# A four-layer graph network on eight cores: memsets first, conv2 split in four, degrees on ScalarE, ten heads biased by GpSimd

### What is the reference?

```python
def _L0_gnn_ref(x, adj, W_t, b_t, W_h, theta):
    in_degrees = jnp.sum(adj, axis=-1)
    norm = jnp.power(in_degrees + 1e-06, -0.5)[..., None]
    f_hom = jnp.einsum('bnd,de->bne', x, theta) * norm
    f_hom = jnp.einsum('bnm,bmd->bnd', adj, f_hom) * norm
    f_het = jnp.einsum('bnd,de->bne', x, W_h)
    gate = jax.nn.sigmoid(jnp.einsum('bnd,de->bne', x, W_t) + b_t)
    return jax.nn.elu(gate * f_hom + (1.0 - gate) * f_het)
def _L1_gnn_ref(x, adj, eps, W1, b1, W2, b2):
    h = (1.0 + eps) * x + jnp.einsum('bnm,bmd->bnd', adj, x)
    return jax.nn.relu(h @ W1 + b1) @ W2 + b2
def _L2_gnn_ref(x, ...):
    # x_conv: 1x1 conv, batch norm, relu, 17-tap conv2, batch norm, + x, relu
    # x_nmp: exp(-squared distance) * adj, times relu(x @ w_msg.T + b_msg)
    # then a GRU cell of [x_conv, x_nmp] with state x
    ...
def _L3_gnn_ref(h, edge, adj_mask, W_q, W_k, W_v, W_e, W_o):
    # 8 heads of 16
    scores = einsum(q, k) / math.sqrt(HD) + einsum('bij,h->bhij', edge, W_e[:, 0])
    scores = jnp.where(adj_mask[:, None], scores, -jnp.inf)
    attn = jax.nn.softmax(scores, axis=-1)
    return einsum(attn, v) @ W_o.T
# x is (32, 256, 128), adj is (32, 256, 256), all float32
x = _layernorm(x + _L0_gnn_ref(x, adj, ...))
x = _layernorm(x + _L1_gnn_ref(x, adj, ...))
x = _layernorm(x + _L2_gnn_ref(x, adj, ...))   # mask = adj
x = _layernorm(x + _L3_gnn_ref(x, adj, adj, ...))
```

### Which lines change?

1. VectorE's memsets become a function of their own, `clear`, and run first; the rest of its setup (`fold_norms`) and `setup_edges` run later.
2. The degree sum moves from VectorE (one reduction for each graph) to ScalarE (two copies for each graph with an accumulated sum). GpSimd takes the first graph's root before the batch-norm roots.
3. The high and low parts of conv2 are made in four pieces in place of two. The convolution is still done in two halves of taps, of 8 and 9 in place of 9 and 8.
4. The ten last heads (6 and 7 of graph 2, all of graph 3) are not seeded. GpSimd computes `edge` = mask - w_e * adj in two instructions, and VectorE's shift adds `edge` in place of the mask. Their first score matmul starts the bank, and the two primings of graph 3 are gone.
5. The orders of all four engines are changed.

```diff
+EDGED = tuple((a, h) for a in (BATCH - 2, BATCH - 1) for h in range(HEADS) if (a, h) >= (BATCH - 2, HEADS - 2))
-TAP_HALVES = [range(0, TAPS // 2 + 1), range(TAPS // 2 + 1, TAPS)]
-CONV2_PARTS = [slice(taps.start * D, taps.stop * D) for taps in TAP_HALVES]
+TAP_PARTS = [range(0, 4), range(4, 8), range(8, 12), range(12, TAPS)]
+TAP_HALVES = [range(0, 8), range(8, TAPS)]
+CONV2_PARTS = [slice(taps.start * D, taps.stop * D) for taps in TAP_PARTS]
...
+        edge = sb("edge", [P, len(EDGED), T * N])
...
+            def edge_bias(a, h):
+
+                place = EDGED.index((a, h))
+                if place == 0:
+                    pool.wait_ge(ready["minus_we"], 1)
+                pool.wait_ge(loaded["adj"][a], 16)
+                pool.wait_ge(ready["mask"], a + 1)
+                pool.tensor_scalar(edge[:, place], adj_in[:, a].rearrange("p t m -> p (t m)"), minus_we[:, h:h + 1], 1.0,
+                                   ALU.mult, ALU.mult).then_inc(ready["edge_part"], 1)
+                pool.wait_ge(ready["edge_part"], place + 1)
+                pool.tensor_tensor(edge[:, place], edge[:, place], mask[:, a % 2], ALU.add).then_inc(ready["edge"], 1)
...
             setup()
+            degree_norm(0)
             batch_norm_roots()
-            degree_norm(0)
+            degree_norm(1)
             layer_norm(0, 0)
-            degree_norm(1)
             degree_norm(2)
             residual_bias(0)
             layer_norm(0, 1)
             layer_norm(1, 0)
+            split_conv2(0)
+            split_conv2(1)
+            split_conv2(2)
+            degree_norm(3)
             residual_bias(1)
-            split_conv2(0)
-            degree_norm(3)
-            split_conv2(1)
+            split_conv2(3)
             layer_norm(1, 1)
...
             layer_norm(2, 1)
+            edge_bias(2, 6)
+            edge_bias(2, 7)
             layer_norm(1, 3)
...
             layer_norm(2, 3)
+            edge_bias(3, 0)
+            edge_bias(3, 1)
             layer_norm(3, 1)
+            edge_bias(3, 2)
+            edge_bias(3, 3)
+            edge_bias(3, 4)
+            edge_bias(3, 5)
+            edge_bias(3, 6)
+            edge_bias(3, 7)
             layer_norm(3, 2)
...
+            def degree(g):
+                act.wait_ge(loaded["adj"][g], 16)
+                wait(act, "deg", T * g)
+                for t in range(T):
+                    act.activation(adj_copy[:, t], adj_in[:, g, t], ACT.Copy, accum_out=deg[:, g, t:t + 1]).then_inc(ready["deg"], 1)
...
-            def degree(g):
-                dve.wait_ge(loaded["adj"][g], 16)
-                dve.tensor_reduce(deg[:, g], adj_in[:, g], AX_X, ALU.add).then_inc(ready["deg"], 1)
...
             def shift(a, h):
 
-                dve.wait_ge(ready["mask"], a + 1)
+                if (a, h) in EDGED:
+                    dve.wait_ge(ready["edge"], EDGED.index((a, h)) + 1)
+                    bias = edge[:, EDGED.index((a, h))]
+                else:
+                    dve.wait_ge(ready["mask"], a + 1)
+                    bias = mask[:, a % 2]
...
-            degree(0)
+            clear()
             front_het(0, 0)
-            setup()
             front_het(0, 1)
-            setup_edges()
+            masks(0)
             front_mix(0)
             front_relu(0)
             front_elu(0)
-            degree(1)
-            degree(2)
+            front_het(1, 0)
             front_norm(0)
-            front_het(1, 0)
             front_het(1, 1)
+            fold_norms()
             gin_sum(0)
...
-                pe.wait_ge(ready["seeded"], HEADS * a + 2 * pair + 2)
+                seeded = (a, 2 * pair) not in EDGED
+                if seeded:
+                    pe.wait_ge(ready["seeded"], HEADS * a + 2 * pair + 2)
+                else:
+                    wait(pe, "shifted", freed(a, pair))
...
-                                             start=False, stop=k is k_lo, tile_position=(ROWS * (h % GH), 0),
-                                             skip_group_check=True)
+                                             start=not seeded and k is k_hi, stop=k is k_lo, tile_position=(ROWS * (h % GH), 0),
+                                             skip_group_check=seeded)
...
-            prime_layer()
```

More of the change, by code:

```diff
@@ L194, in score_bank, with freed, seeds_before @@
             return (score + [la, lc])[h % 4] if a == BATCH - 1 else score[h % 2]
-        def freed(a, h):
-            return T * (HEADS * a + h - (3 if a == BATCH - 1 and h >= 4 else 1))
+        def freed(a, pair):
+            return T * (HEADS * a + 2 * pair - (2 if a == BATCH - 1 else 0))
         def turn_bank(a, h):
             return lb if a == BATCH - 1 and h % 2 else turned
+        def seeds_before(a, h):
+            return sum((b, k) not in EDGED for b in range(a + 1) for k in range(HEADS) if (b, k) < (a, h))
         def kept(a, h):
@@ L496, in seed @@
                     act.wait_ge(ready["k_lo"], a + 1)
[L497 to L500, removed]
+                wait(act, "shifted", T * (HEADS * a + h - 1))
                 act.wait_ge(loaded["adj"][a], 16)
@@ L527, in keep_oT @@
                 act.activation(oT_all[:], att[:, 0:N], ACT.Copy).then_inc(ready["oT_all"], 1)
+            degree(0)
             front_hom(0)
@@ L534, in _ @@
             front_exp(0)
+            degree(1)
             front_less1(1)
             front_hom(1)
+            front_gate(1)
+            degree(2)
             keep_x1T(0)
-            front_gate(1)
+            hidden(0)
             front_exp(1)
-            hidden(0)
+            front_less1(2)
+            split_weights()
             front_hom(2)
-            split_weights()
-            front_less1(2)
+            front_gate(2)
             split_conv2(0)
             split_conv2(1)
+            split_conv2(2)
             keep_x2T(0)
+            degree(3)
             keep_x1T(1)
             conv1_out(0)
-            front_less1(3)
-            front_gate(2)
+            split_conv2(3)
+            squares(0)
             hidden(1)
-            squares(0)
-            messages(0)
             round_factors(0)
-            front_hom(3)
             front_exp(2)
             nearness(0)
+            front_hom(3)
+            messages(0)
             conv_out(0)
             round_nmpT(0)
-            seed(0, 0)
+            front_gate(3)
             reset_gate(0)
-            front_gate(3)
             keep_x2T(1)
@@ L567, in _ @@
             squares(1)
+            front_less1(3)
+            round_factors(1)
             keep_x3T(0)
-            round_factors(1)
-            front_exp(3)
-            messages(1)
+            seed(0, 0)
             round_keys(0)
@@ L574, in _ @@
             seed(0, 1)
+            messages(1)
             nearness(1)
+            front_exp(3)
             keep_values(0)
@@ L638, in _ @@
             squares(3)
+            round_factors(3)
+            exponentials(1, 4)
             seed(1, 6)
-            exponentials(1, 4)
-            round_factors(3)
             seed(1, 7)
-            messages(3)
[L644 to L651, removed]
+            exponentials(1, 5)
+            keep_turned(1, 4)
+            nearness(3)
+            keep_x3T(2)
+            exponentials(1, 6)
+            seed(2, 0)
+            keep_turned(1, 5)
+            round_keys(2)
+            messages(3)
             round_queries(2)
             seed(2, 1)
+            exponentials(1, 7)
             conv_out(3)
+            keep_turned(1, 6)
             round_nmpT(3)
-            keep_turned(1, 6)
-            exponentials(1, 7)
-            exponentials(2, 0)
             seed(2, 2)
             seed(2, 3)
+            exponentials(2, 0)
             reset_gate(3)
             exponentials(2, 1)
+            candidate(3)
             keep_sums(1)
-            candidate(3)
-            keep_turned(2, 0)
             seed(2, 4)
             update_gate(3)
+            keep_turned(2, 0)
             seed(2, 5)
@@ L1009, in _ @@
             front_het(2, 1)
+            gin_norm(0)
+            split_weights(0)
             front_norm(1)
-            split_weights(0)
-            gin_norm(0)
             split_weights(1)
-            split_weights(2)
             split_x2T(0)
+            front_het(3, 0)
             gin_sum(1)
-            degree(3)
+            embeddings(0)
             front_mix(2)
             split_c1(0)
+            front_relu(2)
+            split_factors(0)
+            front_elu(2)
             message_bias(0)
-            embeddings(0)
-            front_het(3, 0)
-            split_factors(0)
             gin_out(1)
-            front_relu(2)
             keep_near(0)
             conv_residual(0)
-            gin_norm(1)
             front_het(3, 1)
@@ L1031, in _ @@
             split_nmpT(0)
-            front_elu(2)
+            gin_norm(1)
+            split_weights(2)
             half_state(0)
@@ L1069, in _ @@
             gru_difference(1)
+            embeddings(2)
```

(110 more changed lines are left out.)

166 lines of the change are left out of this document (75 added, 91 removed).

### What did one profiled run look like?

The page is one execution under the profiler, slowest core; times in us unless marked ns, Lnnn a source line. Parts: engine busy times, 40 slices in busy tenths (PEclk is TensorE's granted clock), DMA queues, the critical chain, the costliest instruction groups (busy, mean ns, idle before and its releaser), DMA issues.

```text
span 164.1 us, 3063 instructions; the slowest of 8 cores (160.7 to 164.1 us)
## 1 busy us (share of the span) xinstructions
PE 134.1 (82%) x1011; PEld 112.2 (68%) x1011; DVE 120.9 (74%) x397; ACT 110.4 (67%) x244; POOL 31.5 (19%) x58
## 2 busy tenths in 40 slices
PE   0745785496998999999999999999999698699740
PEld 0251662486997998886997888999777565478420
DVE  0379489949878898888967768987879957656641
ACT  0132349144648287999977997989999789977400
POOL 0221707508024210041400002140010400000202
PEclk9999699879999999999999999999999879956996
DMA  4999970000000000000000000001000000100001
GB/s 99 273 290 295 313 250 4 0 0 4 0 0 2 4 0 0 2 4 0 0 0 4 0 0 8 2 0 32 4 0 0 0 6 0 32 0 0 8 30 32
DMA packets 5664, 6.96 MB, mean 42 GB/s; under 512 B 400, under 2 KB 5264, under 8 KB 5520
## 3 DMA queue, kind: packets, MB, share of 16 engines
q1 hardware_dynamic: 5648, 6.77, 13.9%
HBM read 6.24 MB, written 0.52 MB: 41 GB/s over the span
## 4 chain that ended last, share of the span: by engine, by line
PE 63%; DVE 15%; ACT 10%; issue 5%; DMA 3%; POOL 1%; SPq 1%; POOLq 0%; DVEq 0%; ACTq 0%
PE layer_bank_b L1263 13%; PE turn_bank L1400 7%; PE score_bank L1380 5%; PE att_bank L1417 5%; PE turn_bank L1198 3%; DMA consts<-in_packed 3%; PE node_bank L1213 3%; PE node_bank L1179 3%; DVE x L768 3%; ACT weights L510 3%; PE node_bank L1228 2%; PE layer_bank_a L1294 2%; ACT weightsT L518 2%; DVE c_lo L859 2%; PE node_bank L1331 2%
## 5 line engine op out<-in xcount | busy, mean ns | idle before, releaser
L510 ACT ACTIVATE weights<-weights,lowest 128x256 f32<-128x256 f32 x64 | 28.1, 502 | 0.3 <-DVE lowest L957 0.2
L957 DVE CUSTOM_DVE_ANT_0 weights<-score_bank,mask 128x256 f32<-128x256 f32 x56 | 20.6, 420 | 3.7 <-PE score_bank L1380 2.5
L282 POOL TENSOR_SCALAR var_eps<-moments 128x2 f32<-128x2 f32 x16 | 3.6, 223 | 89.6 <-DVE moments L763 89.6
L1400 PE MATMUL turn_bank<-consts,weights 128*128 128x128 f32 x112 | 18.9, 295 | 1.7 <-ACT weightsT L518 1.2
L502 ACT ACTIVATE score_bank<-adj_in,minus_we 128x512 f32<-128x512 f32 x28 | 19.0, 688 | 0.4 <-issue 0.2
L1400 PEld LDWEIGHTS turn_bank<-consts,weights 128*128 128x128 f32 x112 | 13.4, 149 | 5.8 <-issue 2.8
L518 ACT ACTIVATE weightsT<-turn_bank 128x512 f32<-128x512 f32 x20 | 11.9, 593 | 5.3 <-PE turn_bank L1400 5.2
L1188 PE MATMUL score_bank<-consts,xT_in 128*128 128x384 f32 x16 | 8.6, 665 | 5.6 <-DMA consts<-in_packed 4.6
L284 POOL TENSOR_TENSOR rstd<-var_eps,minus_half 128x2 f32<-128x2 f32 x16 | 11.9, 742 | 1.3
L1263 PE MATMUL layer_bank_b<-c_lo,conv_hi 128*128 128x256 f32 x68 | 9.7, 289 | 1.4 <-DVE c_lo L859 1.4
L1179 PE MATMUL node_bank<-consts,x 128*128 128x128 f32 x24 | 5.5, 317 | 6.1 <-DVE x L768 6.1
(11 more groups left out here) (214 smaller groups left out, 379.2 us busy)
## 6 DMA issues: line engine op xcount, KB each, us to landing
weightsT<-in_conv SPq DMA_DIRECT2D x1, 1088.0 KB, 11.4
adj_in<-in_adj SPq DMA_DIRECT2D x4, 256.0 KB, 7.5
adjT_in<-in_adjT SPq DMA_DIRECT2D x4, 256.0 KB, 7.1
consts<-in_packed SPq DMA_DIRECT2D x1, 960.0 KB, 9.0
consts<-in_packed SPq DMA_DIRECT2D x1, 576.0 KB, 8.6
xT_in<-in_xT SPq DMA_DIRECT2D x4, 128.0 KB, 7.6
x_in<-in_x SPq DMA_DIRECT2D x4, 128.0 KB, 7.0
out<-result SPq DMA_DIRECT2D x4, 128.0 KB, 1.8
```

Source lines behind the costliest of these rows:

```text
L510: act.activation(cols, cols, ACT.Exp, bias=lowest[:, h, t:t + 1], scale=-1.0).then_inc(ready["weight"], 1)
L957: dve.tensor_tensor_reduce(out=weights[:, h % GH, cols], in0=score_bank(a, h)[:, cols], in1=mask[:, a % 2, cols], scale=1.0, scalar=HUGE, ...
L1400: last = pe.transpose(turn_bank(a, h)[:, k * N + t * P:k * N + (t + 1) * P], weights[:, h % GH, t * N + k * P:t * N + (k + 1) * P], const( ...
```

### How fast was the old version?

| | |
|---|---|
| time, median of 3 runs | 166.93 us (165.96 to 167.27) |
| profiled execution | 165.9 us, span 164.1 us on the slowest core |
| spans of the 8 cores | 160.7 to 164.1 us |
| TensorE busy | 134.1 us (82%) |
| VectorE busy | 120.9 us (74%) |
| ScalarE busy | 110.4 us (67%) |
| GpSimd busy | 31.5 us (19%) |
| chain that ended last | PE 63%, DVE 15%, ACT 10%, issue 5%, DMA 3% |

### Faster or slower?

New time over old: 0.961, so faster.

The changed kernel takes 160.45 us (median of 4 runs, 158.53 to 171.94); the kernel before took 166.47 us on the same chip. The ratio is 0.961, with a 95% interval of 0.949 to 0.973. The profiled execution took 160.25 us, with a span of 158.5 us on its slowest core.

The account below looks back on a forecast made before the run. The prediction took the middle to be bound by TensorE, so time could come only from the front and tail. Its terms, 0.8 + 0.2 + 2.0 + 1.0 + 1.3 - 0.7 = 4.6 us, gave 162.3 us, range 159.3 to 165.3.

Parts of the forecast that it names:

- the front: Stretch before the TensorE-bound middle, where TensorE waits: gains of 0.8, 0.2, 2.0 and 1.0 us forecast.
- the tail: Last stretch of the kernel: ten seeds leaving ScalarE and two TensorE primings gone, forecast to save 1.3 us.
- the start: At the kernel's beginning: first graph's degree root ahead of the batch-norm roots, hom_in starting about 0.8 us earlier.
- the degree sums: Ahead of the norm of x: degree sum costs 1.16 us on the chain, mostly covering GpSimd's root; 0.2 us gain.
- 0.7 for costs: Loss set against the gains: GpSimd's biases can hold VectorE's SBUF ops, and ScalarE gets 4 us of sums; 0.7 us.
- the strongest way to the other side: GpSimd's six biases come too late for the last graph's shifts, conv2's pieces stay on chain: 168.5 us; over 1% slower 0.05.
- The first collision: Conv2's 2.61 us GpSimd subtraction stretches VectorE's norm of x to 3.22 us; four pieces were to save 2.0 us.
- in quarters a collision costs 1.3 us at most: Conv2's subtractions in four pieces: each stalls VectorE at most 1.3 us, and some should miss the chain.
- The second collision: Conv2's second GpSimd subtraction stretches VectorE's c_lo to 2.59 us, TensorE waiting 1.4; smaller pieces were to save 1.0 us.

### Why was the prediction right in size and direction, and where it missed?

The prediction was 162.3 us, in a range of 159.3 to 165.3, and the kernel takes 160.45 us against 166.47. The forecast gain was 4.6 us and the measured one 6.0. Part of that fit is luck: the front came out near its sum with another mechanism, and the tail was put far too low.

**The main cause** of the gain is in two parts of about the same size. By the median of the eight cores the span is 7.5 us shorter. The first graph reaches nT, near the end of its GRU, 3.65 us earlier (51.5 to 47.85), by the order and by three changes of the front (the start, the degree sums, conv2 in four pieces). And from the last graph's nT to the end it takes 3.2 us less (40.0 to 36.8), as the ten last heads no longer need ScalarE to write their bias into the score banks. With those ten heads seeded again and all else as changed, the span by the cores goes from 154.65 to 158.65 us, of which about 1 us is that the seeds stand in an order made without them; the time goes from 160.25 to 161.95 us, a step that by itself is not clear of the noise. The last graph's attention, from its keys to its summed heads, goes from 15.65 back to 17.9 us, and before it was 17.6. The biases need the new order. Put into the kernel before in its own order, they bring 1.7 us (0.75 by the cores): the tail is 1.6 us shorter there, but two of the ten biases run beside VectorE's work in the middle, where three instructions went from 1.40 to 3.39 us in all, and the middle is 1.25 us longer; and GpSimd begins its row of six biases about 1 us after the last keys, so that VectorE waits for it 0.69 and 0.53 us.

**The tail was the mis-sized term.** It was put at 1.3 us, from the two places where a seed stood on the chain (0.59 and 0.83 us), less 0.7 for costs. It measured 3.2 us. The chain was read on the slowest core alone, one of two whose mean TensorE clock was 0.72 to 0.73 of full speed from 145 to 155 us. On the other six cores seeds hold the chain for 3.3 to 3.8 us, near what came. ScalarE was also full there, 11.76 of the 12 us from 136 to 148 us on core 3 of the kernel before, and every exponential stood behind the seeds in its queue. Which of the two counts, the shorter queue or the step less ahead of the scores, was not run.

**That GpSimd's biases would be a cost** was part of the 0.7 us, and that they would come late was the strongest way to the other side. They take 1.91 us a head (0.72 and 1.19), as estimated at 2. They are nearly late: VectorE waits 0.32 us twice for one, the last included. With the bias made in one instruction, the last one was ready 6.3 us earlier, and the stretch from the last graph's first shift to its summed heads fell by 0.43 us (12.66 to 12.23); so that is what the row costs there, and not the loss that was feared. In the kernel before's order they cost more, the 1.25 us in the middle. That the shifts, which read PSUM, would not be held by GpSimd was right: 0.42 us beside it.

**The front's sum was about right, its mechanism partly wrong.** Forecast were 0.8 + 0.2 us for the start and degree sums and 2.0 + 1.0 us for conv2, 4.0 us in all; the first graph reaches its GRU's nT 3.65 us earlier. All numbers that follow are medians of the cores, where no core is named.

- The start: the first degree's root was to come earlier, and did, from 8.02 us in place of 8.91. But x1's norm gained only 0.46 us of the 1.0 forecast (16.80 to 16.34), as the new order puts the second degree's root ahead of the layer norm's on GpSimd.
- The first collision: the step "in quarters a collision costs 1.3 us at most" failed. Three of the four pieces run back to back, 3.96 us without a gap, and VectorE's norm of x1 beside them took 2.52 us. The norm that TensorE waited for took 0.60 in place of 3.22 us since VectorE now runs it before them. That is the order and not the pieces: with the order alone and conv2 in two parts it took 0.60 us too, and the norm of x1 2.63. The stall moved to less urgent work but was not gone, and conv2's first pass started 2.3 us earlier (37.2 to 34.9) where 3.0 us had been counted for all ahead of it.
- The second collision: 1.0 us was forecast off it. From the first pass over conv2 to the one with its low part it went from 7.07 to 5.60 us, 1.5 us; on core 3 TensorE's wait for c_lo had been 1.48. With the order alone and conv2 in two parts the same stretch took 6.86 us. So here the pieces are the likely gain, as the last one is alone and smaller.

**The order** was named in the forecast as one of the changes but had no term. Alone, with the other parts undone, it takes 165.10 us, 1.7 us less than before (0.45 by the cores). The start, the degree sums and the pieces bring the next 3.15 us (3.05 by the cores). How these three share it was not run, and is only read from traces: about 1.4 us ahead of conv2's passes, about 1.3 inside them.

The ladder by the time is 166.79, 165.10, 161.95 and 160.25 us, in steps of 1.7, 3.15 and 1.7; by the cores the steps are 0.45, 3.05 and 4.0. Steps by the time and by the cores differ by up to 2.3 us, as the time is that of the slowest core, and which cores have a stretch of lower granted clock changes from run to run.

### What carries over to other kernels?

Read the chain on several cores before a term is sized by it: the slowest core's showed 1.4 us of seeds, six of eight showed 3.3 to 3.8, and about 3 us came. A full queue (ScalarE, 11.76 of 12 us) said the same. A chain that runs through an engine for 12 us says that this engine came last, not by how much: here a load cut by 6.3 us brought 0.43 us, because the waits it ended were 0.32 us each and the next limit stood close behind. Moving work to GpSimd has a price where it runs beside VectorE's work on SBUF (three instructions went from 1.40 to 3.39 us in all), and the order of tasks can decide it: the same ten biases brought 0.75 us in one order and about 3 in another. So first choose what VectorE runs ahead of GpSimd's block; of conv2's four pieces the three that ran back to back saved next to nothing (the norm they held took 2.52 us, and 2.63 with two parts), and only the one that stood alone seems to have paid.

### What did the hardware show that was not expected?

- GpSimd's subtraction in three pieces of 512 columns behind one another took 3.96 us, 1.32 each, and VectorE finished only w_lo (1.49 us, 0.42 alone) and a pair of norms (2.50 us, 0.60 alone) beside it. A short GpSimd instruction was stretched as well just behind them: the 128x2 addition for a degree took 1.34 us, where its like take 0.22. VectorE's w_lo, with two SBUF inputs, ran from 31.20 us for 1.35 us beside it. GpSimd's timeline, core 3:

```profile
31.27 1.34 POOL L291 TENSOR_SCALAR deg_eps<-deg 128x2 f32<-128x2 f32 x1
```

- A ScalarE copy with an accumulated sum is two instructions, 404 ns and 188 ns for a read of the accumulator; a graph's two copies, four instructions, took 0.92 us on the chain, against 0.67 us for VectorE's one reduction. The sum itself is not cheaper on ScalarE; what the move alone is worth was not run.
- The granted clock of TensorE averaged 0.72 from 12 to 24 us on cores 4 and 5 of the changed kernel, a mean of time at its two levels (1.2 and 2.4 GHz), in a stretch in which it was busy 8.40 and 8.46 of 12 us; on cores 0 to 3 and 7 the mean was 0.86, with 6.84 to 9.03 us busy. Core 4 ended 3.85 us after the median of the eight.
